# Attention vectors as a wide multiply and a reduction, and the edge mask on VectorE, in a graph network with experts

**Trace summary.** How to read it: one execution, slowest core, us unless ns; L and a number is a source line. 1 busy time by engine, 2 the same in 40 slices (tenths; PEclk the granted TensorE clock), 3 DMA queues, 4 the chain that set the end, 5 groups by cost and what they waited for, 6 DMA issues and landing times. The chain is left out here.

```text
span 2330.8 us, 36639 instructions
## 1 busy us (share of the span) xinstructions
PE 1995.9 (86%) x11260; PEld 1284.6 (55%) x11261; DVE 1480.5 (64%) x2465; ACT 1132.7 (49%) x2288; POOL 794.3 (34%) x630
## 2 busy tenths in 40 slices
PE   5899999999996829999975597999999999980997
PEld 2444444444444727777732444777344777540997
DVE  1299999999995874333348675777373777438011
ACT  5777777777773314555510514665002666210332
POOL 4188888888880012444453000000000000001453
PEclk9999999999998957999988698999999999995998
DMA  5565565555552424778544313000012100331894
GB/s 162 168 164 154 153 155 156 155 155 154 155 155 80 93 82 147 264 254 261 186 127 125 103 44 116 22 22 1 18 44 89 57 22 1 109 110 35 227 275 93
DMA packets 200742, 285.13 MB, mean 122 GB/s; under 512 B 116698, under 2 KB 128677, under 8 KB 196543
## 3 DMA queue, kind: packets, MB, share of 16 engines
q0 software_dynamic: 98272, 142.08, 22.0%
q1 hardware_dynamic: 100158, 137.67, 19.4%
q10 hardware_dynamic: 2209, 4.07, 0.5%
HBM read 233.52 MB, written 49.84 MB: 122 GB/s over the span
## 5 line engine op out<-in xcount | busy, mean ns | idle before, releaser
L565 POOL DMA_INDIRECT p_s<-node_table,e_src_rows x320 | 497.9, 1556 | 106.9 <-issue 106.9
L2007 PE MATMUL g_psO<-g_h,g_ring 125*125 125x257 f32 x1600 | 372.7, 388 | 20.0 <-DVE g_ring L2139 10.6
L2007 PEld LDWEIGHTS g_psO<-g_h,g_ring 125*125 125x125 f32 x1600 | 296.8, 190 | 92.4 <-DVE g_stage L2133 26.6
L703 PE MATMUL p_psW<-e_w,p_hid 64*125 64x512 f32 x640 | 274.6, 652 | 39.6 <-ACT z L580 25.3
L622 DVE TENSOR_TENSOR g_b<-z,p_s 125x1536 f32<-125x1536 f32 x160 | 273.1, 1746 | 0.0
L711 PE MATMUL p_psM<-g_b 125*32 125x384 f32 x648 | 244.9, 525 | 15.3 <-DVE g_b L622 6.5
L580 ACT ACTIVATE z<-p_psW 125x512 f32<-125x512 f32 x320 | 186.7, 583 | 132.3 <-PE p_psW L703 132.3
L715 PE MATMUL p_psM<-g_b 125*32 125x256 f32 x648 | 216.3, 418 | 0.0
L714 PE MATMUL p_psM<-g_b 125*32 125x256 f32 x648 | 207.6, 404 | 0.0
L713 PE MATMUL p_psM<-g_b 125*32 125x256 f32 x648 | 190.8, 421 | 0.0
L585 ACT ACTIVATE p_of<-e_node_ids,z 125x314 bf16<-125x314 f16 x320 | 176.0, 550 | 9.2 <-PE p_psC L720 5.9
(11 more groups left out here) (357 smaller groups left out, 3756.8 us busy)
## 6 DMA issues: line engine op xcount, KB each, us to landing
p_ring<-in_L_ffn_weights SPq DMA_DIRECT2D x32, 1025.0 KB, 7.2
slot_rows<-p_y POOLq DMA_DIRECT2D x70, 256.0 KB, 4.4
p_w1s<-in_L_ffn_w SPq DMA_DIRECT2D x16, 1024.0 KB, 8.9
g_a<-in_L_ffn_w SPq DMA_DIRECT2D x16, 1024.0 KB, 7.0
hidden<-g_b SPq DMA_DIRECT2D x40, 250.0 KB, 3.3
p_hid<-hidden SPq DMA_DIRECT2D x160, 62.5 KB
g_rb<-receiver_rows SPq DMA_DIRECT2D x16, 610.4 KB
p_s<-node_table,e_src_rows POOLq DMA_INDIRECT x320, 5.1
```

Of the source, the lines that this page charges most:

```text
L565: pool.indirect_dma_start(s[:, g % 4, c, :, :].rearrange("p k u -> p (k u)"), None, node_table, bass.IndirectOffsetOnAxis(ap=src_rows[:, g ...
L703: nc.tensor.matmul(psW[c % 2][0:P, :], hid[part, b, c // 2, :], w4[part, :], start=True, stop=True)\
L2007: last = nc.tensor.matmul(psO[0:P, j, 0:HW], ring[:, i % RING, j * P:(j + 1) * P], h[:, s, hd, :], start=s == 0, stop=s == T - 1)
```

**Starting point.**

| what | value |
|---|---|
| time, median of 3 runs | 2332.56 us (2331.3 to 2332.77) |
| time of the profiled execution | 2332.56 us |
| its span in the profile | 2330.8 us |
| PE busy | 1995.9 us (86%) |
| DVE busy | 1480.5 us (64%) |
| ACT busy | 1132.7 us (49%) |
| POOL busy | 794.3 us (34%) |
| mean granted clock of TensorE | 0.920 |

**Computes.**

```python
def gat_conv(x, src, dst, W, att_src, att_dst, bias):      # HEADS 4, HID 256
    h = (x @ W).reshape(N, HEADS, HID)
    a_src = jnp.sum(h * att_src, axis=-1)
    a_dst = jnp.sum(h * att_dst, axis=-1)
    e = jax.nn.leaky_relu(a_src[src] + a_dst[dst], NEG_SLOPE)
    m = jax.ops.segment_max(e, dst, num_segments=N)
    e = jnp.exp(e - m[dst])
    s = jax.ops.segment_sum(e, dst, num_segments=N)
    alpha = e / (s[dst] + 1e-16)
    msg = alpha[:, :, None] * h[src]
    out = jax.ops.segment_sum(msg, dst, num_segments=N)
    return out.reshape(N, HEADS * HID) + bias
...
src = jnp.concatenate([edge_index[0], loops])              # every node gets a loop
dst = jnp.concatenate([edge_index[1], loops])
h = gat_conv(x, src, dst, W1, att_src1, att_dst1, b1)      # x: layer norm of the stream
h = jax.nn.relu(h)
h = gat_conv(h, src, dst, W2, att_src2, att_dst2, b2)
h = jax.nn.relu(h)
return h @ fcW + fcb
```

**Change tried.**

`attention_vectors` takes one multiplication over all four heads (1024 elements a partition) and, after a wait for it, one reduction over the last axis to four sums, in place of four fused products with sums of 256 elements each. The mask is made by VectorE behind the loop's addition, as (count equal to 0) times FAR, in place of ScalarE's Relu with a bias; it is now -1e30 where there is no edge, and the search for the largest score adds it where it subtracted it. The constant tile `away` and its memset go.

```diff
--- before.py
+++ after.py
@@ -1709,7 +1709,6 @@
 
         ident = sb("ident", [128, 128])
         eps = sb("eps", [P, 1])
-        away = sb("away", [P, 1])
         rows16 = sb("rows16", [P, 2, NW], U16)
         rows = sb("rows", [P, 2, 4 * CQ])
         att = sb("att", [128, 2, HEADS * HC_GAT])
@@ -1749,7 +1748,6 @@
                 tick = Ticks(pool, consts)
                 identity(nc, pool, tick, ident[:])
                 tick(nc.gpsimd.memset(eps[:], EPS))
-                tick(nc.gpsimd.memset(away[:], -FAR))
 
             @block.vector
             def _(v):
@@ -1763,7 +1761,7 @@
                     if t == 2:
                         v.wait_ge(w_in, 48)
                     if 2 <= t < 2 + KD:
-                        attention_vectors(nc, v, wa_ok, ws, att, prod, wa, t - 2)
+                        attention_vectors(nc, v, tick, wa_ok, ws, att, prod, wa, t - 2)
                     v.wait_ge(rows_in[t % 2], 16 * (t // 2) + 16)
                     if t >= 2:
                         v.wait_ge(turned, t - 1)
@@ -1774,6 +1772,9 @@
                     v.wait_ge(widened, t + 1)
                     own = rows[:, t % 2, t * P:(t + 1) * P]
                     nc.vector.tensor_tensor(own, own, ident[0:P, 0:P], ALU.add).then_inc(looped, 1)
+                    v.wait_ge(looped, t + 1)
+                    nc.vector.tensor_scalar(far[:, t, :], rows[:, t % 2, 0:N], 0.0, FAR, ALU.is_equal, ALU.mult)\
+                      .then_inc(far_ok, 1)
 
             @block.tensor
             def _(pe):
@@ -1798,7 +1799,7 @@
 
             @block.scalar
             def _(act):
-                act.wait_ge(consts, 4)
+                act.wait_ge(consts, 3)
                 norm.root(act, 1)
                 for t in range(T):
                     act.wait_ge(x_turned, t + 1)
@@ -1806,9 +1807,6 @@
                                          psX[:, t % 2, 0:KD * P].rearrange("p (k n) -> p k n", k=KD), ACT.Copy)\
                       .then_inc(xt_ok, 1)
                 for t in range(T):
-                    act.wait_ge(looped, t + 1)
-                    nc.scalar.activation(far[:, t, :], rows[:, t % 2, 0:N], ACT.Relu, bias=away[:], scale=FAR)\
-                      .then_inc(far_ok, 1)
                     act.wait_ge(turned, t + 1)
                     for k, (a, b) in enumerate(PARTS):
                         last = nc.scalar.activation(
@@ -1817,17 +1815,16 @@
                     last.then_inc(cnt_ok, 1)
 
 
-def attention_vectors(nc, v, wa_ok, ws, att, prod, wa, k):
+def attention_vectors(nc, v, tick, wa_ok, ws, att, prod, wa, k):
 
 
     for i in range(2):
         if k:
             v.wait_ge(wa_ok, 2 * k - 1 + i)
-        for hd in range(HEADS):
-            own = slice(hd * HC_GAT, (hd + 1) * HC_GAT)
-            last = nc.vector.tensor_tensor_reduce(out=prod[:, i, own], in0=ws[:, k, own], in1=att[:, i, own], scale=1.0,
-                                                  scalar=0.0, op0=ALU.mult, op1=ALU.add, accum_out=wa[:, k, i, hd:hd + 1])
-        last.then_inc(wa_ok, 1)
+        n = tick(nc.vector.tensor_tensor(prod[:, i, :], ws[:, k, :], att[:, i, :], ALU.mult))
+        tick.wait(n)
+        nc.vector.tensor_reduce(wa[:, k, i, :], prod[:, i, :].rearrange("p (h c) -> p h c", h=HEADS),
+                                AX.X, ALU.add).then_inc(wa_ok, 1)
 
 
 def graph_attention(nc, name, xt, kl, ws, wa, att_src, att_dst, bias, cnt, far, h, sender_rows, receiver_rows, xt_new,
@@ -2083,7 +2080,7 @@
                 if vectors:
                     v.wait_ge(att_in, 32)
                     for k in range(kl):
-                        attention_vectors(nc, v, wa_ok, ws, att, prod, wa, k)
+                        attention_vectors(nc, v, tick, wa_ok, ws, att, prod, wa, k)
 
                 for hd in range(HEADS):
                     v.wait_ge(rb_in[hd % 2], 16 * (hd // 2) + 16)
@@ -2095,7 +2092,7 @@
                             v.wait_ge(wa_ok, 2 * kl)
                         nc.vector.tensor_tensor_reduce(
                             out=ring[:, 2 * (i % 2):2 * (i % 2) + 2, :].rearrange("p a n -> p (a n)"),
-                            in0=rb[:, hd % 2, 0, :], in1=far[:, t, :], scale=1.0, scalar=FAR, op0=ALU.subtract, op1=ALU.max,
+                            in0=rb[:, hd % 2, 0, :], in1=far[:, t, :], scale=1.0, scalar=FAR, op0=ALU.add, op1=ALU.max,
                             accum_out=most[:, t, hd:hd + 1]).then_inc(max_ok, 1)
                 v.wait_ge(max_ok, HEADS * T)
                 v.wait_ge(asd_ok, 1)
```

**Outcome.** The kernel now needs 0.53% more time.

The kernel took 2343.66 us after the change (median of 7, 2338.46 to 2349.13) against 2332.56 us before (median of 7, 2328.64 to 2333.61). The ratio is 1.0053, 95% interval [1.0041, 1.0065]: slower by 9.6 to 15.2 us. The profiled execution was slower still, 2353.07 us, above all seven timed ones. Of the 20.6 us by which its span exceeds that of before, 9.9 lie ahead of the setup, where no code was changed (its first widening of counts starts at 1301.68 us and not at 1291.82). So stages are compared here by their own lengths, not by the span.

The account below looks back on a forecast made before the run. VectorE was taken to bound the setup, TensorE the second layer. A setup ending about 10.8 us later plus a wait of about 1.0 us made +11.8 us, 2344.4 us, range 2340.5 to 2349.0.

Parts of the forecast that it names:

- The price of the vectors: Setup: a side costs about 2.40 us, 1.01 more than four fused products; eight sides add 8.1 us on VectorE's path.
- The strongest way to no slowdown: VectorE runs wide multiply and reduction at twice their rows' rate; only some 3 us of mask remain, about 2335.5 us; same: 0.06.
- The mask: Setup: the far mask, moved to VectorE, costs 0.85 us a tile, ten times 8.5 us, part of it hidden in waits.
- The loads set the pace of the end: End of the setup: most of the last four masks hide in waits for count loads, whose latency then paces the end.
- The second layer's wait: Head of the second layer: TensorE waits about 1.0 us for the new attention vectors.
- VectorE's end: Second layer: sixteen sides of vectors start at 1641.64 and end at about 1680.1 us instead of near 1664.
- TensorE's side: Head of the second layer: TensorE, busy without a pause, wants the vectors at 1679.12 us.
- the sum: Whole kernel: the predicted slowdowns add up to +11.8 us, giving 2344.4 us.
- The first layer is unchanged: First layer: it has no vectors, and the other sign of the mask costs nothing.

**Why the prediction was nearly right, and where it was not.**

**The main cause.** The new attention vectors lengthen VectorE's unbroken chain in the setup of the graph layers. Two sides of one block of weights take 4.78 us where the four-head fused products took 2.77, four times, +8.0 us; the masks of three tiles add 2.5. Together VectorE takes 28.18 us in place of 17.61 from the landing of the weights to the sixth tile of counts, and the next stage started 16.88 us behind that point both before and after (16.1 and 15.7 when both were profiled again). With the vectors alone changed, that stretch was 25.63 us and the kernel 1.0031 times as long (1.0017 to 1.0046); with the mask alone it was 20.16 us and the ratio 1.0008 (0.9993 to 1.0023). The whole change took 2343.66 us against 2332.56, ratio 1.0053 (1.0041 to 1.0065).

**The price of the vectors was right.** The prediction took 2.40 us for a side, a multiply and a reduction over 1024 elements, 1.01 more than four fused ones; the trace has 2.39. Fewer instructions don't help: the fused form passes each element once, the new one passes 1024 elements twice, 1218 and 1220 ns. The strongest way to no slowdown that it named, both at twice the rate of their rows, did not happen. It took the row of a tensor_scalar for a sign of such a rate, but that row, 542 ns for 512 elements, is 1.06 ns an element against 1.20 for the multiply's 1224 ns over 1024, not half. The Trainium skill, "VectorE: DVE Perf Modes", says in "The perf-mode tier table" that fp32 tensor_scalar in SBUF reaches twice the rate, while tensor_tensor in fp32 and tensor_reduce stay at one. The trace agrees: 814 ns for the mask, a tensor_scalar over 1250 elements, against 1218 ns for the multiply and 1220 ns for the reduction over 1024.

**The mask: right in size and hidden as foreseen, but the size does not follow from its row.** It was put at 0.85 us a tile; a tile became 0.84 us longer. By its length the row it was read from, 542 ns for 512 elements, would give 1.32 us for 1250, so this term came out right without a row that bears it. Of ten masks, three show. Those of the first two tiles, 1.7 us where the prediction hid 2.1, ran for the most part in the wait for the weights, which fell from 3.13 to 1.66 us. Those from the sixth tile on ran in waits that VectorE had there already: ahead of the eighth to the tenth tile it waited 5.30 us before and 2.01 after, for count loads but for 1.38 us that the profile puts down to ScalarE's mask. The prediction had the setup end 10.8 us later; it was 10.66 us longer in the first pair of profiles and 9.67 in the second, where TensorE's last transposes ran at full clock after the change.

**The loads set the pace of the end: shown.** With the count tiles in four buffers in place of two and all else as after the change, the waits for loads vanished, the eighth and the tenth tile started 5.08 us apart in place of 6.09, and the setup was 48.57 us against 51.89, 2.2 us of it by the loads and 1.1 by TensorE's clock.

**The second layer's wait: wrong.** The prediction added 1.0 us, a wait of TensorE for the vectors at the head of the second layer. No profile with the new vectors shows it: TensorE came to them 44.3 to 44.4 us into the layer, VectorE was done after 43.3 to 43.7, and with these vectors there alone the kernel took 0.9998 times the time of before (0.9984 to 1.0012). VectorE's end was foreseen within half a microsecond (1680.1 - 1636.3 = 43.8 us). What failed was TensorE's side: the sum took the 42.8 us of the profile of before as the property of the code. It was the shortest of the eight profiles; the same kernel had 44.25 us the next time, and the kernel with the mask alone moved, which has the old vectors there, 44.38. The difference is the granted clock, at 1.2 GHz for 2.9 us of the layer's head in the one and for 5.8 to 6.2 us in the others (0.64 against 0.50 over the first four microseconds, 1.00 against 0.73 to 0.78 over the next four). Whether TensorE would wait for the new vectors where its clock rises that early, no profile shows.

**"The first layer is unchanged": true of the code, not of its time.** It took 303.27 and 302.04 us before and 300.48 and 299.05 after. Where TensorE ended the setup and began the layer at full clock, its first 24 products took 8.55 us, and 11.41 where both were at half. The kernel with the new vectors in the second layer alone, which has the old setup and first layer, also had 300.82 us, and the one with the mask alone moved, which has the new mask, 303.25. So the shorter times are not the new mask's, and 2.9 of the 4.2 us between the longest and the shortest of the four profiles before and after lie in those 24 products. That the rest is the clock's too was not shown.

**What stays open.** From the first widening to the end, the two profiles after the change are on average 8.9 us longer than the two before (1049.7 and 1046.9 against 1039.0 and 1039.8). The timed difference is 9.6 to 15.2 us, and 7.9 to 15.2 us when measured again. The rest, one to six microseconds if there is any, would lie in stages ahead, whose code is the same: the setup began at 1301.68 and 1298.00 us after the change and at 1291.82 and 1294.99 before it, but such starts spread from 1289.07 to 1296.12 over the other kernels. The late start of the first profile after the change arose in the stage over the edges, 10.3 us longer there than before, and that did not repeat: in the second it ended as in the kernel before (last product at 715.3 and 715.4 us). Whether the change has a hand in the 3.0 us that remain was not settled. Nor is it explained why four load buffers brought the timed ratio down to 1.0016 (1.0001 to 1.0031), some 8 us below the whole change, where the setup became 1.8 to 3.3 us shorter. That the sum came so close to 11.1 us is in part luck: one term, the wait, was not there, and what may stand in its place was not forecast.

**What to carry to other kernels.**

Before a fused product-and-sum is split into a wide product and a wide sum to save instructions, compare elements, not instructions. The split passes every element twice: a head of 256 elements took 346 ns fused, its sum read out included, and takes about 600 ns as its share of the split. Work moved to another engine costs only where that engine's chain has no wait to hide it: walk the timeline and count the places with a wait, as with the three masks of ten. A margin of one or two microseconds between two engines at the head of a stage can't be read from one profile.

**What the runs showed of the hardware.**

The granted clock at the head of a stage varies from one execution to the next with the same code: the first 24 products of the first layer took 11.41 and 10.55 us in the two profiles before, 9.90 and 8.55 in the two after. At the first of these TensorE had run its last transposes of the setup at a clock of 0.50 (1.2 GHz), at the last at 1.00 (2.4 GHz). The Trainium skill, "TensorE: Matmul & The Clock Gate", Part 1, says that the point at which a kernel's products become fast differs between its runs; these profiles agree.

In the setup after the change an instruction of VectorE that waits for the one before it starts later than one that doesn't: the reduction starts 1.26 us after the start of its 1.23 us multiply (1308.51 to 1309.77), the next multiply 1.14 us after the start of a reduction of 1.22 us (1309.77 to 1310.91), before its recorded end.
